# Moving two scatters and part of a second sort into the search of a graph attention kernel

### Which function is being tuned?

```python
x = x + involution(layernorm(x))                  # 4 x 64 x 64 x 128
t = layernorm(tokens(x))                          # M = 16384 tokens of 128
h = t @ W_gat                                     # 4 heads x 4 experts
src, dst = edge_index (524288 random edges, drawn from 0 .. 32767) + one loop per node
e = leaky_relu(a_src[src] + a_dst[dst], 0.2)      # a_src, a_dst: per node and head, from h
ee = exp(e - segment_max(e, dst)[dst])
alpha = ee / segment_sum(ee, dst)[dst]
agg = segment_sum(h[src] * alpha, dst) + b_gat
scores = layernorm(agg).mean(over heads)          # 4 experts
w = softmax(top2(scores))
out = x + sum over the chosen experts of w * (gelu(t @ W1[e] + b1[e]) @ W2[e] + b2[e])
```

### Which lines change?

Passes of the sort over 2560 columns are issued as 2048 and 512 columns (`compare`). GpSimd scatters the runs' first terms right behind its window gathers, and VectorE places those after the first ahead of `sort_rest`. 15 of the 26 first passes of `sort_rest` are put at three places in and before the search. 8 chunks of the experts stand behind the search, not 13; the exchanges 15 to 23 have 2 instead of 1. In the first steps the carried rows are stored and fetched in the second half of a step; the fix of the last step but one is fetched ahead of the trip and mended ahead of it; the sums' buffer is cleared earlier; `place_around` moves to the front of ScalarE's half.

```diff
...
 ZERO_PARTS = 6
 KEYS_FROM = CHUNKS // 2 + 6
 EXCHANGES = 2 * (LOG_E - LOG_C)
-EXPERT_CHUNKS = {-1: 11, 13: 13, 15: 1, 17: 1, 19: 1, 21: 1, 23: 1, 25: 1, 27: 2}
+EXPERT_CHUNKS = {-1: 11, 13: 8, 15: 2, 17: 2, 19: 2, 21: 2, 23: 2, 25: 1, 27: 2}
+REST_IN_WAITS = (4, 10, 15)
 SKIP = float(1 << 20)
 TR, FA = True, False
...
             windows(0, 0, rounds, 0)
             rows_of(0, 28, 44)
             windows(0, 1, rounds, 0)
+            scatter_starts(0)
             rows_of(0, 44, T)
+            pool.wait_ge(wide_counted, 1)
+            scatters = pool.value_load(scat_i[0:1, 0:1], min_val=2, max_val=TILES)
+            with pool.Fori(1, scatters) as t:
+                scatter_starts(t)
             def trip(t):
                 pool.wait_ge(trip_placed, t + 1)
...
                 if (j, u) != (0, 0):
                     begin_half(k, u, b)
                     rows_of(2 * b + u)
-                if (j, u) == (0, 1):
-                    scatter_starts(0)
-                if (j, u) == (1, 0):
-                    pool.wait_ge(wide_counted, 1)
-                    scatters = pool.value_load(scat_i[0:1, 0:1], min_val=2, max_val=TILES)
-                    with pool.Fori(1, scatters) as t:
-                        scatter_starts(t)
-                if u == 0 and (not isinstance(k, int) or k > 2):
+                early_steps = isinstance(j, int) and j >= 0
+                if u == early_steps and (not isinstance(k, int) or k > 2):
                     store_fix(k - 3)
-                if u == 0 and (not isinstance(k, int) or k > 1):
+                if u == early_steps and (not isinstance(k, int) or k > 1):
                     fetch_fix(k - 2, b)
                 if (j, u) == BLOCKS_AT:
                     find_rows(1, 2)
...
             tail = halves_of_steps(pool, lambda: (pool.wait_ge(counted, 1), pool.value_load(cnti[0:1, 1:2], min_val=FIRST_PAIRS, max_val=MAX_PAIRS - 2))[1], half)
             store_fix(tail - 1)
+            fetch_fix(tail, 0)
             pool.wait_ge(own_stored, 32)
             pool.wait_ge(trips_ready, 1)
             trips = pool.value_load(trips_i[0:1, 0:1], min_val=1, max_val=EDGES[1])
             with pool.Fori(0, trips) as t:
                 trip(t)
-            for b in (0, 1):
-                fetch_fix(tail + b, b)
-                store_fix(tail + b)
+            store_fix(tail)
+            fetch_fix(tail + 1, 1)
+            store_fix(tail + 1)
             pool.wait_ge(fix_stored, 16 * (tail + 2))
             pool.nop(nofuse=True)
             pool.wait_ge(agg_cleared, 1)
...
             done = [EXCHANGES]
             def half(k, u, j, pair, b):
+                place_around(k, u, pair, 2 * b + u)
                 if some(k) and u == 1 and (not isinstance(k, int) or k > 1):
                     fix_exponentials(k - 2)
                 end = EXCHANGES + SORTED_BY.get((j, u), 0)
...
                     act.activation(hx[:, 0:2], hx[:, 0:2], ACT.Exp).then_inc(own_weighed, 1)
                 if some(k) and u == 0:
                     chain_exponentials(k - 1)
-                place_around(k, u, pair, 2 * b + u)
                 edge_exponentials(k, u)
             act.wait_ge(counted, 1)
             tail = halves_of_steps(act, lambda: act.value_load(cnti[0:1, 1:2], min_val=FIRST_PAIRS, max_val=MAX_PAIRS - 2), half)
+            fix_exponentials(tail)
             act.wait_ge(trips_ready, 1)
             trips = act.value_load(trips_i[0:1, 0:1], min_val=1, max_val=EDGES[1])
             with act.Fori(0, trips) as t:
                 act.wait_ge(trip_scored, t + 1)
                 act.activation(trip_e[:, :, :], trip_e[:, :, :], ACT.Exp).then_inc(trip_weighed, 1)
-            fix_exponentials(tail)
             chain_exponentials(tail + 1)
             fix_exponentials(tail + 1)
             for v in (0, 1):
...
                 a, b = src, to
                 if part is not None:
                     a, b = (z[:, part * UNIT:(part + 1) * UNIT] for z in (a, b))
+                if part is None and a.shape[1] > STAGE:
+                    compare(a[:, 0:STAGE], b[:, 0:STAGE], cmp_bit, dir_bit)
+                    return compare(a[:, STAGE:], b[:, STAGE:], cmp_bit, dir_bit)
                 if dir_bit is None:
                     va, vb = halves(a, cmp_bit), halves(b, cmp_bit)
                     dve.tensor_tensor(vb[:, :, 0], va[:, :, 0], va[:, :, 1], ALU.max if down else ALU.min)
...
                 sort_units(bufs, WAYS[0])
                 merge(bufs, low_bits, None, WAYS[0])
+            rest_passes = [(j, k) for k in range(LOG_RUN, LOG_UNIT) for j in reversed(range(k))]
+            def start_rest(first, end):
+                bufs = sorting[1]
+                for j, k in rest_passes[first:end]:
+                    compare(bufs[0], bufs[1], j, k)
+                    bufs.reverse()
+                    flush()
             def sort_rest():
+                start_rest(REST_IN_WAITS[-1], len(rest_passes))
                 bufs = sorting[1]
-                for k in range(LOG_RUN, LOG_UNIT):
-                    for j in reversed(range(k)):
-                        compare(bufs[0], bufs[1], j, k)
-                        bufs.reverse()
-                        flush()
                 for j in low_bits:
                     compare(bufs[0][:, 0:STAGE], bufs[1][:, 0:STAGE], j, LOG_UNIT)
                     compare(bufs[0][:, STAGE:], bufs[1][:, STAGE:], j, None, down=True)
...
             keep_lowest()
             sort_kept()
             sort_levels(0, 0, EXCHANGES)
+            start_rest(0, REST_IN_WAITS[0])
...
             widest_runs()
             find_rank(0, 2)
             new_sources(0, 1, 0, 0)
+            start_rest(REST_IN_WAITS[0], REST_IN_WAITS[1])
             find_rank(0, 3)
             dve.wait_ge(zeros_stored, 16 * zero_stores)
             dve.wait_ge(own_stored, 16)
...
             for u in (0, 1):
                 new_sources(1, u, 0, 1)
             count_rounds(0)
+            start_rest(REST_IN_WAITS[1], REST_IN_WAITS[2])
             flush()
             rounds = dve.value_load(span_i[0:1, 0:1], min_val=1, max_val=ROUNDS)
             find_nodes(0, 0, rounds, 0)
...
                 dve.tensor_tensor(to[:, :, 1:], add[:, :, 1:], old[:, :, 1:], ALU.add).then_inc(fix_ready, 1)
                 flush()
+            scatters = dve.value_load(scat_i[0:1, 0:1], min_val=2, max_val=TILES)
+            with dve.Fori(1, scatters) as t:
+                dve.wait_ge(starts_scattered, 16 * t)
+                place_starts(t)
+            flush()
             sort_rest()
             done, counts = [0], []
...
                     flush()
                     dve.tensor_tensor(sinks[:, :], sinks[:, :], sinks0[:, :], ALU.add).then_inc(ends_ready, 2)
                     own_terms()
+                    dve.memset(agg_parts[:, :, :, 0], -BIG)
+                    dve.memset(agg_parts[:, :, :, 1:], 0.0).then_inc(agg_cleared, 1)
                 if some(k) and u == 0:
                     chain_runs(k - 1, 1 - b)
                 edge_scans(k, u, j, pair, b)
-            scatters = dve.value_load(scat_i[0:1, 0:1], min_val=2, max_val=TILES)
-            with dve.Fori(1, scatters) as t:
-                dve.wait_ge(starts_scattered, 16 * t)
-                place_starts(t)
-            flush()
             tail = halves_of_steps(dve, lambda: dve.value_load(cnti[0:1, 1:2], min_val=FIRST_PAIRS, max_val=MAX_PAIRS - 2), half)
+            mend(tail, 0)
             trips = dve.value_load(trips_i[0:1, 0:1], min_val=1, max_val=EDGES[1])
             with dve.Fori(0, trips) as t:
                 trip(t)
-            mend(tail, 0)
             chain_runs(tail + 1, 1)
-            dve.memset(agg_parts[:, :, :, 0], -BIG)
-            dve.memset(agg_parts[:, :, :, 1:], 0.0).then_inc(agg_cleared, 1)
             mend(tail + 1, 1)
```

### Where does the old version spend its time?

One profiled execution on the slowest core, in us unless ns is written; L12 is line 12 of the kernel. 1 busy time (PEld: TensorE's weight loads), 2 busy tenths in 40 slices (PEclk: granted clock), 3 DMA queues, 4 the chain that ended last, 5 costly groups with the idle time before them and its releaser, 6 DMA issues.

```text
span 2818.3 us, 22492 instructions
## 1 busy us (share of the span) xinstructions
PE 1002.4 (36%) x4867; PEld 677.4 (24%) x4867; DVE 2191.0 (78%) x4223; ACT 779.3 (28%) x1624; POOL 1259.4 (45%) x1234
## 2 busy tenths in 40 slices
PE   5778777499421002998423123323000000000000
PEld 3555444266311001665222112212000000000000
DVE  5989999999989739996988999997764313822888
ACT  3555555244211001443332222322100000000443
POOL 0000000000000067873777767777777777736740
PEclk8756777699655556999666566657555555555555
DMA  2222324972000111332121211213322122343676
GB/s 62 71 63 71 81 69 171 332 106 78 34 0 0 11 22 21 92 88 83 38 43 24 39 36 27 43 20 55 48 36 24 20 18 16 47 41 82 188 248 220
DMA packets 257715, 195.00 MB, mean 69 GB/s; under 512 B 101592, under 2 KB 207445, under 8 KB 257239
## 3 DMA queue, kind: packets, MB, share of 16 engines
q1 hardware_dynamic: 189766, 114.21, 17.2%
q0 software_dynamic: 44544, 37.27, 8.0%
q10 hardware_dynamic: 23314, 42.60, 4.6%
HBM read 94.51 MB, written 99.73 MB: 69 GB/s over the span
## 4 chain that ended last, share of the span: by engine, by line
DVE 30%; POOL 24%; DVEq 14%; PE 13%; issue 11%; ACT 4%; DMA 3%; SPq 0%; ACTq 0%; POOLq 0%
POOL sb_rows_g L808 21%; DVE sb_xi L1713 5%; DVE sb_xi L1706 4%; DVEq L1722 4%; PE bank L1051 4%; PE bank L1041 3%; PE bank L964 2%; DVE sb_inv L1413 2%; DVE sb_hid_y L1548 2%; DVE sb_xi L1738 2%; DVEq L1444 2%; DVEq L1434 2%; PE bank L1030 1%; DVE sb_y_new L2285 1%; DVE sb_xi L1761 1%
## 5 line engine op out<-in xcount | busy, mean ns | idle before, releaser
L808 POOL DMA_INDIRECT sb_rows_g<-scr_node,sb_srcs x1024 | 1057.0, 1032 | 312.1 <-issue 311.8
L1713 DVE TENSOR_TENSOR sb_xi<-sb_xi 128x128 f32<-128x128 f32 (+4 forms) x744 | 374.1, 568 | 25.9 <-ACT sb_xi L1201 14.6
L1030 PE MATMUL bank<-sb_ident,sb_xi 128*128 128x128 f32 x448 | 100.6, 413 | 577.3 <-DVE sb_xi L1707 297.8
L1051 PE MATMUL bank<-sb_w,sb_hid_y 128*128 128x128 f32 x2048 | 262.6, 281 | 0.0
L1041 PE MATMUL bank<-sb_tnT_in,sb_w 128*128 128x512 f32 x512 | 236.6, 614 | 56.8 <-DVE sb_sinks L1904 32.9
L1051 PEld LDWEIGHTS bank<-sb_w,sb_hid_y 128*128 128x128 f32 x2048 | 238.2, 191 | 29.0 <-issue 29.0
L808 POOL DMA_INDIRECT sb_hid_y<-scr_level,sb_row_at x8 | 7.8, 975 | 506.3 <-DVE sb_row_at L1472 504.2
L1706 DVE TENSOR_TENSOR sb_xi<-sb_xi 128x768 f32<-128x768 f32 (+3 forms) x232 | 219.4, 946 | 14.7 <-issue 1.4
L1030 PEld LDWEIGHTS bank<-sb_ident,sb_xi 128*128 128x128 f32 x448 | 86.6, 218 | 589.9 <-DVE sb_xi L1707 302.3
L1224 ACT ACTIVATE sb_hid_y<-bank,sb_b1c 128x512 f32<-128x512 f32 x256 | 163.6, 691 | 224.5 <-PE bank L1041 222.7
L1707 DVE TENSOR_TENSOR sb_xi<-sb_xi 128x768 f32<-128x768 f32 (+3 forms) x232 | 218.3, 941 | 0.0
(11 more groups left out here) (346 smaller groups left out, 2172.7 us busy)
## 6 DMA issues: line engine op xcount, KB each, us to landing
scr_expert_out<-sb_y_new ACTq DMA_DIRECT2D x64, 512.0 KB, 3.8
sb_y_in<-scr_expert_out SPq DMA_DIRECT2D x32, 1024.0 KB, 6.7
scr_state<-sb_zeros POOLq DMA_DIRECT2D x6, 3072.0 KB, 41.1
sb_rows_g<-scr_node,sb_srcs POOLq DMA_INDIRECT x1024, 2.5
scr_state<-sb_state SPq DMA_DIRECT2D x16, 768.0 KB, 6.4
scr_tnT<-sb_tnT SPq DMA_DIRECT2D x34, 256.0 KB, 2.0
sb_tnT_in<-scr_tnT ACTq DMA_DIRECT2D x34, 256.0 KB
sb_xa<-in_x SPq DMA_DIRECT2D x64, 128.0 KB, 2.5
```

The lines of the kernel that those rows point to most:

```text
L808: pool.indirect_dma_start(to, None, table, bass.IndirectOffsetOnAxis(ap=index, axis=0), **kw).then_inc(s, 16)
L1030: last = pe.transpose(bank[b][:, m * P:(m + 1) * P], src[:, (4 * b + m) * P:(4 * b + m + 1) * P], ident[:, :])
L1051: last = pe.matmul(po[:, e * C:(e + 1) * C], hid[u][:, 2 * e + a, r * P:(r + 1) * P], w2[:, e, a], start=FA, stop=e == EXPERTS - 1 and a == 1)
L1713: last = dve.tensor_tensor(vb[:, :, d, :, c], va[:, :, d, :, 0], va[:, :, d, :, 1], ALU.min if c == d else ALU.max)
```

### What were the times without the change?

| what | before |
|---|---|
| time, median of 3 runs | 2832.78 us (2830.34 to 2839.84) |
| profiled execution: its own time, its span | 2820.0 us, 2818.3 us |
| busy: DVE (VectorE), POOL (GpSimd) | 2191.0 us (78%), 1259.4 us (45%) |
| busy: PE (TensorE), ACT (ScalarE) | 1002.4 us (36%), 779.3 us (28%) |
| chain that ended last, by engine | DVE 30%, POOL 24%, DVEq 14%, PE 13%, issue 11% |
| `L808` gathers of `sb_rows_g` | 1024, 1032 ns each, 311.8 us of issue between them |

### What was expected?

The prediction took GpSimd's row gathers to bound the kernel past the search. Its terms, 19 + 14 + 10 = 43 us less with perhaps 2 us back, gave 2792 us, range 2768 to 2815 us.

### Faster or slower?

Run time went down by 1.1%.

| what | before | after |
|---|---|---|
| time, median of 4 runs | 2832.47 us | 2801.09 us (2795.77 to 2812.31) |
| ratio, 95% interval | 1 | 0.989 [0.9853, 0.9926] |
| profiled execution: its own time, its span | 2820.0 us, 2818.3 us | 2812.31 us, 2810.6 us |
| start of the sort in that profile (the first operation over the 4096 columns of edges) | 517.8 us | 544.8 us |
| from there to the first gather of `sb_agg` | 2032.8 us | 1998.9 us |

The two spans alone would say 8 us: the involution ahead of the sort, which the change does not touch, ends anywhere from 517.8 to 544.8 us in the eight profiles of this study, and the profile after has the latest.

The account below looks back on a forecast made before the run.

Parts of the forecast that it names:

- its three terms: Savings forecast for GpSimd's stop at the scatters (19 us), its wait for carried rows (14 us) and VectorE's wait at the end (10 us).
- GpSimd sets the pace behind the search: Past the search, GpSimd's 1024 row gathers, 0.3 us apart, set the pace, as long as VectorE delivers sources two steps ahead.
- The early scatters are worth 42.5 - 23 = 19 us: At the heads' terms, moving both scatters to the search removes GpSimd's 42.5 us stop and adds about 23 us.
- The later store takes 14 us out of the wait for carried rows: In the first steps, later storing and reading of carried rows removes about 14 us of GpSimd's 26.3 us wait.
- VectorE's 49 us are lead, not time: About 15 sort passes, 49 us, leave the stretch ahead of VectorE's first step; most lies in waits and becomes lead.
- The end gives 10 us: At the end, the fetch ahead of the trip removes about 10 us of VectorE's 12.1 us wait for sb_fixs.
- The cut passes cost a few us, paid from the lead: Cutting the sort passes adds operations on VectorE, a few us per step, paid from its lead.
- The way to a slower kernel, through two chunks of experts between exchanges: Five extra chunks hold back exchanges and VectorE by 25 us each; GpSimd waits, about 2855 us; chance of slower 0.06.

### Why the time came out as forecast, for another reason

The forecast was 2792 us (2768 to 2815); measured were 2801.09 us, 31 us less than before. Time and direction were met, but the causes that the forecast gave for two of its three terms were wrong. That they came near in size is luck: it counted the stops that would go, and most of them went, for another reason than the edits that it named.

**The main cause.** The kernel became faster because VectorE starts its steps about 50 us sooner (the first product of the scans stands 835.0 us behind the start of the sort before and 782.4 us after), so that GpSimd, with its 1024 gathers, no longer waits for it inside the steps. The 15 sort passes in the search's waits are what this cannot do without: with them put back into the second sort, and all else of the change kept, the kernel took 2829.14 us, as long as before (ratio 0.9986, 0.9965 to 1.0008), VectorE mended the first carried rows, the correction that GpSimd then stores, 1169.2 us behind the start of the sort (1170.4 us before, 1124.3 us after), and GpSimd waited 33.5 us for the second carried rows. With the lead and the new order at the end alone, without the early scatters, the later store and the cut passes, the kernel took 2769.43 us, twice the gain.

The lead has a second source, to which the forecast gave no gain: the experts moved away from behind the search, with ScalarE's copy (`place_around`) ahead in its half. In the kernel before, VectorE is through with the second sort at 1311.3 us and then stands 22.3 us for that copy, which ScalarE makes only behind the 13 chunks of experts:

```profile
1333.60 1.22 DVE L2016 TENSOR_TENSOR sb_hot<-sb_rel,bank 128x1024 f32<-128x1024 f32 x1 [22.28 <-ACT bank L1250]
```

In the kernel after, this wait is gone. By this row the passes alone would only have made VectorE stand there longer. That is read from the trace and not shown by a run, as neither of the two edits was tried alone.

**GpSimd sets the pace behind the search: failed for the kernel before.** The forecast took each stop of GpSimd there as time. But in the profile of the kernel before, the chain of work that ended last has no gather in it from the end of the search, at 1106 us, to the first mend of carried rows, at 1688 us. It runs through the experts on TensorE to 1331 us, then through the steps on VectorE and ScalarE, and only then through the gathers (start, length, engine and line; pieces of that chain):

```profile
1106.61 8.85 PE bank L1041 x16
...
1328.71 2.00 PE bank L1051 x16
...
1352.73 2.29 DVE sb_new L2077
...
1684.39 3.39 ACT sb_state L1261
...
1705.12 2.53 POOL sb_rows_g L808
```

So GpSimd's stops up to there were slack ahead of a mend that came no sooner without them: with only the scatters moved, it stands 1170.3 us behind the start of the sort, where it stood at 1170.4 us. For the kernel after the step holds: the chain runs through gathers from 1150 us to the last of them at 2480 us, and they follow each other at 0.3 us without another stop. The Trainium skill, "Perfetto Trace Analysis", section 'What "DMA-bound" means', names this form of bound: an issuing engine whose track is solid with DMA slices spends that time on descriptors and not on moving data. The trace agrees in so far as GpSimd is busy 1028 of 1331 us from 1149 to 2480 us while the DMA engines are busy 27% of it.

**The early scatters are worth 42.5 - 23 = 19 us: failed as a cause.** The size of the new stop was met within 0.6 us (23 us forecast; 23.6 us measured, 18.9 and 4.7). But most of the stop that it was set against would have gone anyway: with only the scatters put back, the old place waits 10.3 us, since the second sort now ends sooner, and the kernel takes 2784.42 us, 16.7 us less than with the whole change. With only the scatters moved, in the kernel before, nothing was gained (2834.09 us, ratio 1.0012): of the 21.4 us taken out, 15.3 us came back as longer waits at the next two things that GpSimd needs of VectorE, the fetch and the store of the first carried rows, and its instructions ahead of them took 6.6 us longer. The forecast measured each part against the kernel before, while the parts act on the same wait.

**The later store takes 14 us out of the wait for carried rows: failed as a cause.** The wait of 16.4 us is gone, but with the later store put back it stays gone (2793.22 us), because VectorE mends 46 us sooner.

**VectorE's 49 us are lead, not time: failed.** The size was about right: with the passes put back, the first product of the scans comes 45.0 us later (827.4 against 782.4 us behind the start of the sort). The judgement was not. The forecast checked the lead against the sources of the gathers two steps on, for which GpSimd waits in neither kernel, and not against the carried rows: in the kernel after, VectorE is 16.2 us ahead of GpSimd at the second store of them. So a loss of more than that on VectorE comes through, as with the passes put back, where it mends these rows 44.9 us later and GpSimd waits 33.5 us.

**The end gives 10 us: too large.** From the last gather of rows to the first of the sums 67.6 us became 63.7 us, 3.9 us less. The wait of 12.1 us for the first fix is gone, but the second fix is now waited for (6.7 us), and the wait for the carried chain behind it grew from 1.1 to 5.2 us.

**The cut passes cost a few us, paid from the lead: wrong in place.** The `if` also cuts the 15 passes over 4096 columns of the first sort, ahead of GpSimd's first gather; there 4.8 us lie straight on the path, and with whole passes the stretch from the sort to the sums is 6.3 us shorter. The lead pays as well: with whole passes VectorE mends the first carried rows 13.1 us sooner (1111.2 against 1124.3 us behind the start of the sort). By an estimate from the rows, four whole passes of a 2560-column sort (16 operations) take 12.4 us in the kernel before (31 operations in 24.05 us) and four cut ones 13.43 us (32 operations), which makes 64 ns for each added operation. The Trainium skill, "Perfetto Trace Analysis", section "Optimizing Scalar/DVE Operations", gives about 60 ns of overhead for each VectorE operation on SBUF and advises to group them; the trace agrees.

**The way to a slower kernel, through two chunks of experts between exchanges: did not come.** The 13.8 us for which TensorE stood idle before an exchange were used up, and VectorE's waits for ScalarE's copies of the exchanges went from 10.8 to 12.0 us only; the exchange at 1382.6 us runs beside VectorE's scans, and VectorE waits 2.4 us for its result.

Summed up from the start of the sort: 18.9 us less at the scatters, 16.4 us less at the carried rows and 3.9 us at the end make 39.2 us; less the 5.6 us by which the first rank came later (479.3 against 473.7 us), 33.6 us, where 33.9 us were measured. The sum accounts for GpSimd's time; it does not say which edit made each term.

### What carries over to other kernels?

When one engine runs ahead and stops for another at several places, as GpSimd for VectorE here, the stops hang together: taking out the first moved the wait to the next places, and the late engine's lead shortened them all. So look first at which engine the chain that ended last runs through; a stop of the other one ahead of that is slack. Price an edit against the kernel with the rest of the change in it, and look at every later place at which the two engines meet, the tightest one above all. A part that only moves a wait, or whose wait another part has already removed, should be tried without, as its own cost stays: here leaving three parts out doubled the gain.

### What was not expected of the hardware?

The start of the sort, behind an involution that is the same in all kernels here, lay between 517.8 and 544.8 us in eight profiles. Each kernel was profiled once, and the cause was not looked for. The two extremes fit a spread from execution to execution: they are those of the kernel before, in an execution 12.5 us under that kernel's median, and of the kernel after, in one 11.2 us over its median. A single pair of spans can so mislead by most of what this change is worth. The instruction of a gather also has no fixed length: between 1120 and 1250 us half of GpSimd's row gathers took over 1128 ns before and over 947 ns after, where the shortest are 940 and 943 ns; the two windows do not hold the same gathers, and what slows them was not isolated.
